# The last two down-projection blocks of a transformer layer, dealt out by output half

## The diff under test

In the second half of the tokens, the last two down blocks (i = 6 and 7) are no longer taken block by block with both output halves in each. First both blocks run for output half 0 into `x_bank[0]` (512 columns), then for the first 256 columns of output half 1 into `v_bank`, then for its last 256 columns into `y_bank`. `x_bank[1]` is closed after block 5, and VectorE adds its sum to x early; the sums of `v_bank` and `y_bank` are added to x when each is full. SyncE's stores are the same three parts in the same order.

```diff
@@ -161,7 +161,8 @@
         wh_ready, wl_ready = sem("wh_ready"), sem("wl_ready")
         g_full, g_free, u_full, u_free = sem("g_full"), sem("g_free"), sem("u_full"), sem("u_free")
         acth_ready, actl_ready = sem("acth_ready"), sem("actl_ready")
-        down0_done, down_done = sem("down0_done"), sem("down_done")
+        down0_done, down_done, lastdown_done = sem("down0_done"), sem("down_done"), sem("lastdown_done")
+        ypart_ready = sem("ypart_ready")
         y_ready, stored = sem("y_ready"), sem("stored")
 
         def toks(b, n=1):
@@ -189,6 +190,7 @@
             return 1 + 3 * (i // 2)
 
         y_parts = [(0, half(0)), (1, half(0)), (0, half(1)), (1, toks(HB, 2)), (1, toks(HB + 2, 2))]
+        last_parts = [(0, x_bank[0], slice(0, HT)), (1, v_bank, slice(0, HT // 2)), (1, y_bank, slice(HT // 2, HT))]
 
         block = ctx.enter_context(nc.Block())
 
@@ -374,7 +376,7 @@
                                     h2_h[:, k, half(h)], h2_l[:, k, half(h)], first=k == 0, last=k == KT - 1)
                 mm.then_inc(u_full, 1)
 
-            def down(h, i):
+            def down(h, i, i_end=IT):
                 n = h * IT + i
                 chunk = gate_chunk(i) + 2
                 pe.wait_ge(wl_ready, chunk)
@@ -387,10 +389,22 @@
                 for m in range(KT):
                     r = slice(i % 2 * D + m * P, i % 2 * D + (m + 1) * P)
                     mm = three_pass(x_bank[m][:, :], w_h[:, chunk, r], w_l[:, chunk, r], act_h[:, n % 3, :], act_l[:, n % 3, :],
-                                    first=i == 0, last=i == IT - 1)
+                                    first=i == 0, last=i == IT - 1 or m == 1 and i == i_end - 1)
                     if m == 0 and i == IT - 1:
                         mm.then_inc(down0_done, 1)
                 mm.then_inc(down_done, 1)
+
+            def last_downs(h):
+                for m, dst, cols in last_parts:
+                    for i in (IT - 2, IT - 1):
+                        n = h * IT + i
+                        chunk = gate_chunk(i) + 2
+                        pe.wait_ge(wl_ready, chunk)
+                        pe.wait_ge(actl_ready, n + 1)
+                        r = slice(i % 2 * D + m * P, i % 2 * D + (m + 1) * P)
+                        mm = three_pass(dst[:, cols], w_h[:, chunk, r], w_l[:, chunk, r], act_h[:, n % 3, cols],
+                                        act_l[:, n % 3, cols], first=m == 1 and i == IT - 2, last=i == IT - 1)
+                    mm.then_inc(lastdown_done, 1)
 
             pe.wait_ge(ones_ready, 1)
             warm_up(WARM_UPS[0])
@@ -449,11 +463,14 @@
                     if h == 1 or i >= 2:
                         gate_up(h, i)
                     if i >= 2:
-                        down(h, i - 2)
+                        down(h, i - 2, IT if h == 0 else IT - 2)
                     if h == 0 and i == 4:
                         sum_squares_cut()
-                down(h, IT - 2)
-                down(h, IT - 1)
+                if h == 0:
+                    down(h, IT - 2)
+                    down(h, IT - 1)
+                else:
+                    last_downs(h)
 
         @block.scalar
         def _(act_e):
@@ -721,14 +738,23 @@
                 ve.tensor_tensor(act_l[:, n % 3, :], act[:, n % 2, :], act_h[:, n % 3, :].bitcast(F32),
                                  ALU.subtract).then_inc(actl_ready, 1)
 
-            def residual2(h):
-                for m, cols in y_parts[:KT] if h == 0 else y_parts[KT:]:
+            def residual2():
+                for m, cols in y_parts[:KT]:
                     if m == 0:
-                        dve.wait_ge(down0_done, h + 1)
+                        dve.wait_ge(down0_done, 1)
                     else:
-                        dve.wait_ge(down_done, IT * (h + 1))
-                    ve.tensor_tensor(x[:, m, cols], x_bank[m][:, cols.start - h * HT:cols.stop - h * HT], x[:, m, cols],
-                                     ALU.add).then_inc(y_ready, 1)
+                        dve.wait_ge(down_done, IT)
+                    ve.tensor_tensor(x[:, m, cols], x_bank[m][:, :], x[:, m, cols], ALU.add).then_inc(y_ready, 1)
+
+            def last_residual2():
+                dve.wait_ge(down_done, 2 * IT - 2)
+                ve.tensor_tensor(x[:, 1, half(1)], x_bank[1][:, :], x[:, 1, half(1)], ALU.add).then_inc(ypart_ready, 1)
+                for n, (m, src, cols) in enumerate(last_parts):
+                    dve.wait_ge(lastdown_done, n + 1)
+                    if n == 1:
+                        dve.wait_ge(ypart_ready, 1)
+                    to = y_parts[KT + n][1]
+                    ve.tensor_tensor(x[:, m, to], src[:, cols], x[:, m, to], ALU.add).then_inc(y_ready, 1)
 
             ve.memset(eps[:, :], EPS).then_inc(eps_ready, 1)
             ve.memset(half_pi[:, :], float(np.pi / 2)).then_inc(eps_ready, 1)
@@ -790,7 +816,9 @@
                     if h == 0 and i == 4:
                         scale_h2(1)
                         rest_h2(1)
-                residual2(h)
+                if h == 0:
+                    residual2()
+            last_residual2()
 
         @block.gpsimd
         def _(pool):
```

## The computation

```python
h = ada_rms(x, time_emb, ln1_w, ln1_tw)
q, k, v = heads(h @ Wq.T), heads(h @ Wk.T), heads(h @ Wv.T)
...
ctx = softmax(q @ k.T / sqrt(32)) @ v
x = x + ctx @ Wo.T
res = x
h = ada_rms(x, time_emb, ln2_w, ln2_tw)
mlp = silu(h @ Wg.T) * (h @ Wu.T) @ Wd.T
return res + mlp
```

## Where the time went without the edit

| | us |
|---|---|
| median of 3 runs | 127.42 (126.92 to 128.57) |
| the profiled execution, its own time | 126.87 |
| its span in the trace | 124.9 |
| PE busy | 117.4 (94% of the span) |
| DVE busy | 75.6 (61%) |
| the last two output stores, 128 KB each, issue to landing | 1.9 |

### One profiled run, no edit

The page is one execution under the profiler, slowest core; times in us unless marked ns, Lnnn a source line. Parts: engine busy times, 40 slices in busy tenths (PEclk is TensorE's granted clock), DMA queues, the critical chain, the costliest instruction groups (busy, mean ns, idle before and its releaser), DMA issues.

```text
span 124.9 us, 2166 instructions
## 1 busy us (share of the span) xinstructions
PE 117.4 (94%) x808; PEld 87.9 (70%) x808; DVE 75.6 (61%) x155; ACT 57.9 (46%) x113; POOL 32.5 (26%) x45
## 2 busy tenths in 40 slices
PE   6989799999999995899999999999999999999990
PEld 6957487666764651784788788788887887878860
DVE  2879795877974625489492928564456453255342
ACT  4395576887766669970443677510111101110100
POOL 1026346325441610099599300000000000000000
PEclk9999999999999999999999999999999999999999
DMA  2899990000000000000000000000400000000004
GB/s 59 241 318 387 391 336 5 0 5 0 3 5 0 0 5 0 0 0 0 0 5 0 0 0 0 0 0 0 168 0 5 0 0 0 0 0 3 0 0 168
DMA packets 5209, 6.57 MB, mean 53 GB/s; under 512 B 720, under 2 KB 3152, under 8 KB 5200
## 3 DMA queue, kind: packets, MB, share of 16 engines
q1 hardware_dynamic: 5056, 6.44, 15.1%
q10 hardware_dynamic: 144, 0.00, 0.1%
HBM read 5.40 MB, written 1.05 MB: 52 GB/s over the span
## 4 chain that ended last, share of the span: by engine, by line
PE 86%; DMA 4%; ACT 3%; DVE 2%; SPq 1%; issue 1%; POOL 0%; DVEq 0%; POOLq 0%
PE r_banks L223 12%; PE r_banks L225 12%; PE r_banks L224 12%; PE x_bank L262 7%; PE x_bank L223 6%; PE x_bank L225 6%; PE x_bank L224 6%; PE r_banks L290 4%; DMA wqkv_s<-in_wqkv 4%; PE x_bank L335 3%; PE y_bank L273 2%; PE r_banks L305 2%; PE v_bank L329 2%; PE x_bank L329 2%; PE x_bank L343 2%; PE v_bank L335 1%
## 5 line engine op out<-in xcount | busy, mean ns | idle before, releaser
L539 ACT ACTIVATE gate<-r_banks 128x512 f32<-128x512 f32 x16 | 9.5, 598 | 38.5 <-PE r_banks L225 38.4
L223 PE MATMUL r_banks<-h_h,w_h 128*128 128x512 f32 x64 | 25.9, 405 | 1.0 <-DVE h_l L708 1.0
L717 DVE TENSOR_TENSOR act<-r_banks,gate 128x512 f32<-128x512 f32 x16 | 11.0, 690 | 23.8 <-PE r_banks L225 20.1
L225 PE MATMUL r_banks<-h_h,w_l 128*128 128x512 f32 x64 | 25.3, 395 | 0.0
L224 PE MATMUL r_banks<-h_l,w_h 128*128 128x512 f32 x64 | 25.1, 393 | 0.0
L817 POOL TENSOR_TENSOR w_l<-w_s,w_h 128x512 fp32r<-128x512 f32 x12 | 16.7, 1407 | 17.0 <-ACT w_h L463 17.0
L223 PEld LDWEIGHTS r_banks<-h_h,w_h 128*128 128x128 f32 x64 | 12.0, 188 | 4.4 <-issue 1.4
L721 DVE TENSOR_TENSOR act_l<-act,act_h 128x512 fp32r<-128x512 f32 x16 | 14.0, 874 | 0.5
L224 PEld LDWEIGHTS r_banks<-h_l,w_h 128*128 128x128 f32 x64 | 12.0, 188 | 3.1 <-issue 0.2
L225 PEld LDWEIGHTS r_banks<-h_h,w_l 128*128 128x128 f32 x64 | 12.0, 188 | 3.1
L223 PE MATMUL x_bank<-act_h,w_h 128*128 128x512 f32 x32 | 12.7, 398 | 0.0
(11 more groups left out here) (104 smaller groups left out, 167.6 us busy)
## 6 DMA issues: line engine op xcount, KB each, us to landing
w_s<-in_weights SPq DMA_DIRECT2D x13, 256.0 KB, 6.4
x<-in_x_t SPq DMA_DIRECT2D x3, 256.0 KB, 5.4
out_t<-x SPq DMA_DIRECT2D x3, 256.0 KB, 2.0
tw_s<-in_tw SPq DMA_DIRECT2D x2, 256.0 KB, 4.1
wqkv_s<-in_wqkv SPq DMA_DIRECT2D x1, 320.0 KB, 4.8
x<-in_x_t SPq DMA_DIRECT2D x2, 128.0 KB, 2.8
out_t<-x SPq DMA_DIRECT2D x2, 128.0 KB, 1.9
ident<-in_consts SPq DMA_DIRECT2D x1, 64.0 KB, 5.0
```

The costliest lines, as they stand in the source:

```text
L223: pe.matmul(dst, wh, xh, start=first, stop=False)
L225: return pe.matmul(dst, wl, xh, start=False, stop=last)
L539: nc.scalar.activation(gate[:, n % 2, :], r_banks[:, n % 2, :], ACT.Silu).then_inc(g_free, 1)
L717: ve.tensor_tensor(act[:, n % 2, :], r_banks[:, 2 + n % 2, :], gate[:, n % 2, :], ALU.mult).then_inc(u_free, 1)
```

## Forecast, written ahead of the run

TensorE was taken to bound the kernel up to 121.65 us, with a tail of add and stores behind it. Net 0.42 - 0.05 - 0.07, about 0.3 us less; 127.0 us expected, between 126.4 and 127.7.

## Timing with the edit

The kernel needs nearly the same time, 0.48% less.

Median 126.71 us over 20 runs (126.22 to 128.54), against 127.43 us (126.91 to 129.14, 20 runs) before. The ratio is 0.9952, with a 95% interval of 0.9937 to 0.9967: 0.61 us less, between 0.42 and 0.80. It leaves out executions in a slower state, over 1.5% above the fastest of their kernel, which the medians hold, and so is not the quotient of the medians. Run again in five further rounds, the ratio was 0.9957 (0.9922 to 0.9991).

A forecast was written before the change was run, and what follows sets the result against it.

The forecast's parts named there:

- One add comes off the path: Tail behind TensorE's last matmul: only one add of 0.42 us left, ending near 122.1 instead of 122.53, 0.42 us less.
- Twelve short matmuls: Last two down blocks: six matmuls of 512 columns become twelve of 256 with twelve weight loads, costing 0 to 0.15 us.
- the strongest way to the other side: Shorter matmuls can't hide their loads, each pair takes 0.19 us, twelve cost 0.9 us more; kernel ends near 127.9 us.
- The wait for act_l: Last block: act_l, ready at 119.36, is wanted at 119.38 instead of 120.08; a TensorE stall of 0 to 0.1 us.
- The stores are apart from each other and land as before: Output stores at the kernel's end: they stay apart and their landing is unchanged, with no gain or cost counted.

## Review

### Why the prediction was right in the sign and the range, and wrong in some of its terms

The change made the kernel faster by 0.61 us (0.42 to 0.80, by the ratio of 0.9952; the medians were 127.43 and 126.71 us); 127.0 was forecast, between 126.4 and 127.7, with a gain of about 0.3 us. In the tail, from the start of VectorE's last product (gate times up for the last block) to the end of the span, the gain is 0.38 us (7.42 to 7.04), and it has four parts.

- **One add comes off the path: right in what leaves, mis-sized in the steps.** The prediction held that of the three adds that stood in a row at the end only one of 0.42 us would be left behind TensorE's last matmul, worth 0.42 us. One add is left: it starts at 122.30, 0.04 us after the modelled end of the last matmul (121.98 + 0.28). But the prediction put the two short adds before end to end, until 122.53; the three end at 122.44 (120.98 + 1.46), so that the last add ended 0.79 us behind the modelled end of TensorE's last matmul before (121.65) and 0.46 after (122.26), 0.33 less. Another 0.08 us came from SyncE, which the prediction left out: before, it was busy issuing the second store until 122.51, and the last store left 0.11 us after its add; after the change, 0.03 us. That the two make 0.41, close to the 0.42, is luck. That a single add is left comes from the split into two groups, not from the dealing by output half: with the second half left as one group of 512 columns the tail was 7.44 us, no better than before.
- **Twelve short matmuls: right, and small.** The prediction allowed 0 to 0.15 us in all. From 120.66 to 121.98 there are eleven spacings of 0.12 us, so twelve of them take 1.44 us where six long ones took 1.40: 0.04 us. The weight load, shown as 0.19 us, stays hidden, and the strongest way to the other side, that short matmuls can't hide it and each pair takes 0.19 us, fell. The Trainium skill, "TensorE: Matmul & The Clock Gate", section "Back-to-back issue gap", lists 262 cycles for 256 columns as the gap of a matmul by itself, without weight loads, which makes 0.109 us at 2.4 GHz, an estimate from that page; the trace's 0.12, with a load to each, is a little above.
- **The wait for act_l: mis-sized.** The prediction put a stall of 0 to 0.1 us on TensorE, since block 7's act_l, the rest that VectorE splits off, is wanted at the moment it is ready, and took 0.05. The stall was 0.20 us: 0.43 in the chain where 0.23 is usual. With the passes turned round so that act_l is wanted last, the stall went and the tail fell from 7.04 to 6.83 us. VectorE's row ends at 119.74 (119.05 + 0.69), and the next matmul started at 119.89; the prediction set the end of the row against the moment of need and left nearly nothing for the way between the engines, 0.15 us. The first matmul behind the wait also took 0.07 us longer than usual to its successor (119.89 to 120.19, 0.30 instead of 0.23).
- **"The stores are apart from each other and land as before": wrong.** Before, the three last stores were one queue. They kept the DMA engines at shares of 0.94 to 0.98 from 122.6 to 124.0, and the last store needed 2.35 us to the end of the span. After the change the first 256 KB go out earlier and the last 128 KB find the engines nearly free: 2.15 us. That is 0.20 us of gain that the prediction didn't have. The kernel before with its 256 KB store moved out of the tail (that part of the output left out), and nothing else changed, needed 2.19 us from the last issue and had a tail of 7.22 us instead of 7.42.

So 0.33 + 0.08 - 0.04 - 0.20 + 0.20 = 0.37 us, the 0.38 of the tail within rounding. The two missed terms, 0.15 too little for the stall and 0.20 for the stores, nearly offset each other, so the forecast of about 0.3 us came close to the tail's gain by luck.

The main cause of the tail's gain, stated outright: the change brings the stores forward and apart. Counted from the start of VectorE's last product, the first store, of 256 KB, is issued 0.50 us earlier (3.72 us instead of 4.22) and the last store 0.18 us earlier (4.89 instead of 5.07), and the last store needs 0.20 us less from its issue to the end. That the end does not hang on TensorE and the last add alone, but on the first store too, is shown by another order of the same groups: it had no stall and issued the last store another 0.16 us earlier, but the first one 0.16 us later (121.26 - 117.38 = 3.88); the stores made one full stretch again, and the tail was 7.02 and 7.09 us in two traces, against 7.04 and 6.99 with the change.

What stays open: the time fell by 0.61 us by the ratio (0.42 to 0.80), the tail by 0.38 to 0.43. The start of the tail spread over 0.75 us (117.36 to 118.11) between traces, and no run showed whether the rest of the difference is chance of that spread or something real ahead of the tail. The single steps rest on the traces, one for each run and two for the change and for the other order: the times of the runs that tried them don't set them apart. With the 256 KB store out of the tail the ratio to the kernel before was 1.0006 (0.9977 to 1.0036) though the tail was 0.20 us shorter, and with the passes turned round 0.9962 (0.9942 to 0.9981), no lower than the change itself. Whether the two groups need banks of their own, or would do as well in the old bank, wasn't tried.

### What to carry to other kernels

At a kernel's end, write down three times for each of the last stores: when it is issued, when its data starts, and when the engines are free of the stores ahead of it. Where the engines run without a break from the first to the last, an earlier last add is worth little by itself (here an add 0.21 us earlier left the tail where it was): the first store has to go out earlier too. The issuing engine counts as well: in the kernel before, the last store left when SyncE was done with the one ahead, 0.11 us after its add. When a reordering brings a consumer up to the moment its input is ready, add the way between the engines (0.15 us from the end of VectorE's row to the matmul here), or turn the passes round so that the late operand comes last. Compare tails from a common event, not by whole spans: two equal spans of 124.9 us hid a gain of 0.38 us.

### What the runs showed of the hardware

- A store issued right behind another takes SyncE 0.43 to 0.46 us, one issued after a pause 0.33 us. All five traces in which the last two issues stood back to back show it. How much of the 0.16 to 0.20 us in landing is due to that and how much to the queue was not taken apart; with the 256 KB store gone and the issue still at 0.43 us, 0.16 us came off.
- In the kernel before the last issue followed the end of the second by 0.04 us (122.51 to 122.55), though its add had been done since 122.44. In the order without the stall it was 122.07 to 122.11, with the add done at 122.03.
- 128 KB with the 256 KB store nearly drained or gone took 2.10 to 2.21 us from the issue to the end of the span in five traces, and 2.29 to 2.35 in the three in which the stores made one full stretch.
